# An expert stage rebuilt on 12 packed blocks, seven pairs of weights requested ahead, and four places for the attention's stacks

### What does this kernel compute?

```python
def _moe_forward(x3, gate_w, w_gate_up, w_down, ws_gate_up, ws_down):   # E=32, K=6, C=48, T=1024, h=256
    ...
    topk_w, topk_idx = jax.lax.top_k(probs, K)
    topk_w = topk_w * SCALE
    ...
    pos = jnp.take_along_axis(jnp.cumsum(oh, axis=0) - 1, flat_e[:, None], axis=1)[:, 0]
    valid = pos < C
    slot = jnp.where(valid, flat_e * C + pos, E * C)
    buf = jnp.zeros((E * C + 1, h), x.dtype).at[slot].set(x[tok_idx])
    xb = buf[:E * C].reshape(E, C, h)
    gu = jnp.einsum('ech,ehf->ecf', xb, w_gate_up)
    g, u = jnp.split(gu, 2, axis=-1)
    act = jax.nn.silu(g) * u
    yb = jnp.einsum('eci,eih->ech', act, w_down)
    ...
    out = jnp.einsum('tk,tkh->th', topk_w.astype(x.dtype), y_pairs)
    gu_s = x @ ws_gate_up
    gs, us = jnp.split(gu_s, 2, axis=-1)
    out = out + jax.nn.silu(gs) * us @ ws_down

def _L1_xattn_ref(query, key, value, encoding, Wq, bq, Wk, bk, Wv, bv, Wm, bm):
    ...
    scores = jnp.einsum('bdhn,bdhm->bhnm', q, k) / np.float32(np.sqrt(HD))
    prob = jax.nn.softmax(scores, axis=-1)
    x = jnp.einsum('bhnm,bdhm->bdhn', prob, v)
```

### What was edited?

- Weights: seven pairs are requested before the loop instead of three (four more places, in memory freed from the one-hot and in `XN`); pair k+7 is requested when pair k has been projected up.
- One-hot: kept as 48 columns per expert, in four groups of 8 experts, so that 1,536 slots make 12 turned blocks instead of 16. Two groups are made and indexed before the loop and two within it. The index product gives the token number alone (two columns instead of eight, 64 matmuls for a group); the routing weights are written beside the token rows in DRAM and come with the gather.
- Shared expert: its two products run on DVE, straight from PSUM; two ACT copies and a bias pass go.
- Output of a pair: ACT makes the first bf16 part, DVE the residual, POOL the other two parts; then SP packs the 48 rows of each expert into `Y` by DMA, which the combine waits for.
- Combine: 12 blocks per batch instead of 16; 20 first maxima stand between its matmuls in the last two batches as before.
- Attention: four places for the stacks instead of three; batch b+4 is requested when the scores of batch b are done; key halves of the first two batches are requested before the queries are written.

```diff
-KT0 = E0 * SLOTC // P
+NPR = E0 // 2
+NBLK = E0 * CAP // P
...
+OHG = B * 8 * CAP + 16
...
+AHEAD = 7
...
+NST = 4
...
-        OHT = r2(0, 8192).bitcast(BF16).rearrange("p (k t) -> p k t", k=KT0)
-        Y = r2(8192, 6144).bitcast(BF16).rearrange("p (k s n) -> p k s n", k=KT0, s=3)
...
+        WGX = R1[:, 0:4 * 1408].rearrange("p (s k f) -> p s k f", s=8, k=LB)
+        WDX = R1[:, 5632:5632 + 2048].rearrange("p (s k n) -> p s k n", s=4, k=2)
+        WDN = XN[:, :, :].rearrange("p b l -> p (b l)").rearrange("p (s k n) -> p s k n", s=4, k=2)
...
+        def w_up(k):
+            i = k % AHEAD
+            return WG[:, 2 * i:2 * i + 2] if i < NPAIR else WGX[:, 2 * (i - 3):2 * (i - 3) + 2]
+
+        def w_down(k):
+            i = k % AHEAD
+            if i < NPAIR:
+                return WD[0:HI, 2 * i:2 * i + 2]
+            return WDX[0:HI, 2 * (i - 3):2 * (i - 3) + 2] if i < 5 else WDN[0:HI, 2 * (i - 5):2 * (i - 5) + 2]
...
+        OH = r2(OHG // 2, 2 * OHG).bitcast(BF16).rearrange("p (g n) -> p g n", g=4)
+        OHTS = [r2(OHG // 2 * g, 1536).bitcast(BF16).rearrange("p (k t) -> p k t", k=3) for g in range(4)]
+        YBASE = 5 * OHG // 2
...
+        YT = r2(YBASE + 4608, 4 * YW // 2).bitcast(BF16).rearrange("p (s n) -> p s n", s=4)
...
+        def oh_slots(e, b):
+            a = b * 8 * CAP + CAP * (e % 8)
+            return OH[:, e // 8, a:a + SLOTC]
+
+        def ypieces(k):
+
+            for e in (2 * k, 2 * k + 1):
+                lo = CAP * e
+                while lo < CAP * e + CAP:
+                    hi = min(CAP * e + CAP, lo // P * P + P)
+                    yield SLOTC * (e % 2) + lo - CAP * e, hi - lo, lo // P, lo % P
...
+        KST.append(SA[:, 0:2, :].rearrange("p s n -> p (s n)").bitcast(BF16).rearrange("p (h n) -> p h n", h=NH))
+        QST.append(SHX[:, 0:2048].bitcast(BF16).rearrange("p (h n) -> p h n", h=NH))
...
+            sp.wait_ge(job_act, 8)
+            for k in range(NPAIR, AHEAD):
+                load_up(k)
+                if k < 5:
+                    load_down(k)
+
 
             sp.wait_ge(ln_ok, LN3)
-            sp.dma_start(rows_d.ap()[1:T + 1, :].rearrange("(b s) l -> s b l", b=B), XN[:, :, :])\
-              .then_inc(rows_out, 16)
-
-            for k in range(NPAIR, KT0 + 1):
-                if k < KT0:
-                    sp.wait_ge(gu_pe, k - NPAIR + 1)
-                    load_up(k)
-                if k > NPAIR:
-                    sp.wait_ge(y_pe, k - NPAIR)
-                    load_down(k - 1)
-
-            sp.wait_ge(y_pe, KT0)
+            sp.dma_start(rows_d.ap()[1:T + 1, 0:L].rearrange("(b s) l -> s b l", b=B), XN[:, :, :]).then_inc(rows_out, 16)
+            sp.wait_ge(rows_out, 16)
+            sp.wait_ge(xt_pe, QC)
+            load_down(5)
+            load_down(6)
+            sp.wait_ge(pw_ok, 1)
+            sp.dma_start(rows_d.ap()[1:T + 1, L:RW0].rearrange("(b s) e -> s b e", b=B), EX).then_inc(pw_out, 16)
+
+            def compact(k):
+
+                sp.wait_ge(y_ok, k + 1)
+                for row, n, blk, at in ypieces(k):
+                    sp.dma_start(Y[at:at + n, blk, :], YT[row:row + n, k % 4, :]).then_inc(yc_out[blk], 16)
+
+            for k in range(NPR):
+                if k + AHEAD < NPR:
+                    sp.wait_ge(gu_pe, k + 1)
+                    load_up(k + AHEAD)
+                if k >= 1 and k - 1 + AHEAD < NPR:
+                    sp.wait_ge(y_pe, k)
+                    load_down(k - 1 + AHEAD)
+                if k >= 1:
+                    compact(k - 1)
+            compact(NPR - 1)
+
             sp.dma_start(WA, wa.rearrange("e (k p) r -> p e k r", p=P)).then_inc(ld_ab, 16)
             sp.dma_start(WB, wb.rearrange("e p n -> p e n")).then_inc(ld_ab, 16)
...
+            def kstack(b):
+
+                if b >= NST:
+                    sp.wait_ge(st_pe, UN * (b - NST + 1))
                 else:
                     sp.wait_ge(kst_one, b + 1)
                 for r in range(3):
-                    rows = slice(3 * HD * r, 3 * HD * r + 3 * HD)
-                    for dst, src, part in ((KST, kparts_d, 0), (QST, qparts_d, r)):
-                        sp.dma_start(dst[b % 3][rows, :, :],
...
+                    sp.dma_start(KST[b % NST][3 * HD * r:3 * HD * r + 3 * HD, :, :],
+                                 kparts_d.ap().rearrange("s (d h) (b n) -> (s d) h b n", h=NH, b=B)[:, :, b, :])\
+                      .then_inc(st_in[b % NST], 16)
...
+            def qstack(b):
+
+                if b >= NST:
+                    sp.wait_ge(st_pe, UN * (b - NST + 1))
+                for r in range(3):
+                    sp.dma_start(QST[b % NST][3 * HD * r:3 * HD * r + 3 * HD, :, :],
+                                 qparts_d.ap()[r:r + 3].rearrange("s (d h) (b n) -> (s d) h b n", h=NH, b=B)[:, :, b, :])\
+                      .then_inc(st_in[b % NST], 16)
...
+            sp.wait_ge(kp_out, 16 * QC)
+            kstack(0)
+            kstack(1)
             qout(0)
-            sp.wait_ge(kp_out, 16 * QC)
             sp.wait_ge(qp_out[0], 32)
-            stack(0)
-            stack(1)
+            qstack(0)
+            qstack(1)
             qout(1)
             qout(2)
             maxrow(0)
             sp.wait_ge(qp_out[1], 32)
-            stack(2)
+            for b in (2, 3):
+                kstack(b)
+                qstack(b)
             for b in range(B):
                 if b + 1 < B:
                     maxrow(b + 1)
-                if b + 3 < B:
-                    sp.wait_ge(qp_out[(b + 3) // 2], 32)
-                    stack(b + 3)
                 if b == 0:
                     qout(QC - 1)
+                if b + NST < B:
+                    sp.wait_ge(qp_out[(b + NST) // 2], 32)
+                    kstack(b + NST)
+                    qstack(b + NST)
...
-            pool.wait_ge(kp_out, 16 * QC)
-            def shared(u):
-                n2, f = divmod(u, 3)
-                m = SHF[f][1]
-                pool.wait_ge(sh_th, u + 1)
-                done(pool.tensor_tensor(SGT[0:m, u % 2, :], SGT[0:m, u % 2, :], THS[0:m, u % 2, :], ALU.mult))
-                pool.tensor_tensor(SA[0:m, f, n2 * 512:n2 * 512 + 512], SGT[0:m, u % 2, :], SUP[0:m, u % 2, :],
-                                   ALU.mult).then_inc(sh_act, 1)
-                pool.wait_ge(sh_act, u + 1)
...
             pool.wait_ge(rows_out, 16)
             pool.wait_ge(zrow_out, 16)
-            for k in range(KT0):
+            pool.wait_ge(pw_out, 16)
...
+            def gather(k):
+                pool.wait_ge(ix_ok, k // 4 + 1)
                 if k >= 4:
                     pool.wait_ge(xb_pe, k - 3)
+                    pool.wait_ge(ws_ok, k - 3)
                 pool.indirect_dma_start(XG[:, k % 4, :], None, rows_d.ap(),
                                         bass.IndirectOffsetOnAxis(ap=IX[:, k:k + 1], axis=0))\
                     .then_inc(xg_in[k % 4], 16)
-                if k == 3:
-                    shared(5)
-
-            pool.wait_ge(oht_pe, KT0)
-            pool.wait_ge(ix_pe, 1)
+
+            def wscopy(k):
+
+                pool.wait_ge(xg_in[k % 4], 16 * (k // 4 + 1))
+                pool.tensor_tensor(WH[:, :], XG[:, k % 4, L + 2 * k:L + 2 * k + 2], HM[:, :], ALU.mult).then_inc(wh_ok, 1)
+                pool.wait_ge(wh_ok, k + 1)
+                pool.tensor_tensor(WS[:, k:k + 1], WH[:, 0:1], WH[:, 1:2], ALU.add).then_inc(ws_ok, 1)
+
+            def ysmall(k):
+
+                yt = YT[:, k % 4, :]
+                pool.wait_ge(yr_ok, k + 1)
+                pool.tensor_copy(yt[:, L:2 * L], YR[:, k % 2, :]).then_inc(ym_ok, 1)
+                pool.wait_ge(ym_ok, k + 1)
+                pool.tensor_tensor(yt[:, 2 * L:3 * L], YR[:, k % 2, :], yt[:, L:2 * L], ALU.subtract).then_inc(y_ok, 1)
+
+            for k in range(4):
+                gather(k)
+            wscopy(0)
+            for k in range(NPR):
+                if k + 4 < NPR:
+                    gather(k + 4)
+                if k + 1 < NPR:
+                    wscopy(k + 1)
+                if k >= 1:
+                    ysmall(k - 1)
+            ysmall(NPR - 1)
+            pool.wait_ge(y_ok, NPR)
...
+            def ybig(k):
+
+                act.wait_ge(y_pe, k + 1)
+                act.wait_ge(ws_ok, k + 1)
+                if k >= 4:
+                    act.wait_ge(yc_out[ylastblk(k - 4)], 16 * yparts(ylastblk(k - 4)))
+                act.activation(YT[:, k % 4, 0:L], PS[:, 6 + k % 2, 0:L], ACT.Copy, scale=WS[:, k:k + 1]).then_inc(y0_ok, 1)
...
-            for u in range(2, 6):
-                shared(u)
-
-            pe.wait_ge(rh_ok, 1)
-            for b in range(B):
-                pe.wait_ge(oh_ok, b + 1)
-                for k in range(KT0):
-
-                    last = pe.matmul(PS[:, 0, k * 8:k * 8 + 8],
-                                     OH[:, b, 2 * k:2 * k + 2, :].rearrange("p e c -> p (e c)"),
```

(163 more changed lines are left out.)

184 lines of the change are left out of this document (80 added, 104 removed).

### Where does the old version spend its time?

One profiled execution on the slowest core, in us unless ns is written; L12 is line 12 of the kernel. 1 busy time (PEld: TensorE's weight loads), 2 busy tenths in 40 slices (PEclk: granted clock), 3 DMA queues, 4 the chain that ended last, 5 costly groups with the idle time before them and its releaser, 6 DMA issues.

```text
span 494.2 us, 7223 instructions
## 1 busy us (share of the span) xinstructions
PE 422.6 (86%) x2725; PEld 253.6 (51%) x2725; DVE 293.9 (59%) x601; ACT 166.6 (34%) x288; POOL 154.2 (31%) x221
## 2 busy tenths in 40 slices
PE   0889995869769688699998789889988989899996
PEld 0564443824536344378886544445544545465554
DVE  0588998499917544633547789588857832432212
ACT  1341110133346434200110137457746786311110
POOL 4268998238972210502200210012202222110000
PEclk9999997588859988999999879799979999999999
DMA  7950102200049999550292144255324000000101
GB/s 199 304 158 2 64 32 90 86 1 0 1 124 288 251 258 249 144 171 2 79 159 62 56 96 88 67 98 99 62 39 97 3 4 1 0 1 1 42 1 42
DMA packets 50082, 43.53 MB, mean 88 GB/s; under 512 B 4320, under 2 KB 48768, under 8 KB 50048
## 3 DMA queue, kind: packets, MB, share of 16 engines
q1 hardware_dynamic: 47264, 40.65, 32.0%
q0 software_dynamic: 1056, 2.10, 1.5%
q10 hardware_dynamic: 1728, 0.32, 0.4%
HBM read 36.55 MB, written 6.32 MB: 87 GB/s over the span
## 4 chain that ended last, share of the span: by engine, by line
PE 59%; DMA 16%; DVE 10%; POOL 5%; SPq 4%; ACT 3%; issue 2%; ACTq 1%; DVEq 0%; POOLq 0%
DMA WG<-in_L_ffn_w_gate_up_dram 8%; PE PS L1025 8%; PE PS L1208 6%; DMA R<-qparts_d 6%; PE PS L1171 6%; SPq L342 4%; PE PS L994 4%; PE PS L1067 4%; PE PS L944 3%; PE PS L1052 3%; PE PS L807 3%; PE PS L809 3%; PE PS L808 3%; PE PS L1020 2%; DVE MX L1451 2%
## 5 line engine op out<-in xcount | busy, mean ns | idle before, releaser
L1451 DVE TENSOR_REDUCE MX<-PS 128x2 f32<-128x512 f32 x128 | 84.9, 686 | 24.4 <-PE PS L994 24.3
L693 ACT ACTIVATE R<-PS 128x1024 f32<-128x1024 f32 x64 | 65.4, 1025 | 48.1 <-PE PS L1052 47.9
L994 PE MATMUL PS<-R 72*128 72x256 bf16 x256 | 52.7, 291 | 12.4 <-DMA R<-qparts_d 8.0
L1025 PE MATMUL PS<-R 128*128 128x256 bf16 x384 | 47.0, 275 | 0.0
L1067 PE MATMUL PS<-R 128*32 128x256 f32 x512 | 42.9, 409 | 1.4 <-ACT R L703 1.0
L994 PEld LDWEIGHTS PS<-R 72*128 72x128 bf16 x256 | 19.7, 102 | 43.3 <-DVE MX L1451 19.5
L1052 PE MATMUL PS<-R 75*128 75x256 bf16 x256 | 41.5, 287 | 0.0
L1025 PEld LDWEIGHTS PS<-R 128*128 128x128 bf16 x384 | 37.8, 98 | 5.8
L555 POOL TENSOR_TENSOR X<-X,R 128x256 f32<-128x256 f32 x8 | 5.8, 729 | 107.2 <-ACT R L716 107.2
L420 POOL TENSOR_TENSOR RSB<-RSA,MH 128x2 f32<-128x2 f32 (+2 forms) x20 | 14.2, 711 | 71.7 <-issue 38.5
L944 PE MATMUL PS<-WG,R 128*64 128x352 f32 x128 | 25.2, 517 | 13.1 <-DMA WG<-in_L_ffn_w_gate_up_dram 12.7
(11 more groups left out here) (238 smaller groups left out, 727.6 us busy)
## 6 DMA issues: line engine op xcount, KB each, us to landing
WG<-in_L_ffn_w_gate_up_dram SPq DMA_DIRECT2D x16, 704.0 KB, 12.1
WD<-in_L_ffn_w_down_dram SPq DMA_DIRECT2D x16, 352.0 KB
R<-kparts_d SPq DMA_DIRECT2D x24, 192.0 KB
R<-qparts_d SPq DMA_DIRECT2D x24, 192.0 KB
R<-kpad_d SPq DMA_DIRECT2D x1, 2048.0 KB, 7.8
kparts_d<-SHW SPq DMA_DIRECT2D x4, 384.0 KB, 2.5
qparts_d<-WD SPq DMA_DIRECT2D x4, 384.0 KB, 4.3
CTX<-in_ctx_dram SPq DMA_DIRECT2D x1, 1024.0 KB, 6.7
```

Of the source, the lines that this page charges most:

```text
L693: act.activation(PX[:, G % 4].rearrange("p h m n -> p (h m n)"), PS[:, 2 * (G % 2):2 * (G % 2) + 2, :].rearrange("p a n -> p (a n)"), ACT. ...
L994: last = pe.matmul(PS[:, 4 + H % 2, m * L:m * L + L], QST[b % 3][0:NT, h, m * P:m * P + P], KST[b % 3][0:NT, h, :], start=True, stop=True)
L1025: last = pe.matmul(o, OHT[:, k, b * P:b * P + P], Y[:, k, s, :], start=False, stop=(k == KT0 - 1 and s == 2))
L1451: dve.tensor_reduce(MX[:, H % NH, :], PS[:, 4 + H % 2, :].rearrange("p (m n) -> p m n", m=LB), AX, ALU.max).then_inc(s_max, 1)
```

### What were the times without the change?

| what | value |
|---|---|
| median of 3 runs | 495.93 us (495.64 to 504.11) |
| profiled execution, its own time | 495.98 us |
| its span | 494.2 us, mean granted clock 0.931 |
| PE busy | 422.6 us (86%) |
| DVE, ACT, POOL busy | 293.9, 166.6, 154.2 us |
| stage: routing end to first up-projection | 112.0 to 140.8 us: PE 22.0 busy, POOL 25.0, DMA at 10 GB/s |
| stage: expert loop while the first weights last | 140.8 to 159.7 us: PE 18.9 busy, clock 0.86, 237 GB/s |
| stage: expert loop after that | 159.7 to 213.6 us: PE 40.0 of 53.9 busy, clock 0.94, 213 GB/s |
| stage: combine without and with the first maxima | 213.6 to 251.4 us: PE 37.8 of 37.8; 251.4 to 282.0 us: PE 26.9 of 30.6 |
| stage: attention, 365 to 385 us of it | PE 18.3 of 20, DVE 13.9, clock 0.84 |
| stage: last feed-forward part | 415 to 494 us: PE 71.5 of 79 |
| weight loads | 16 of 704 KB (`WG`) and 16 of 352 KB (`WD`) |

### What happened to the run time?

The edit saved 6.8% of the run time.

The changed kernel takes 467.17 us (median of 4 runs, 461.34 to 469.25), the kernel before 497.88 us (median of 4): a ratio of 0.9322, 95% interval 0.9178 to 0.9467. The profiled execution took 461.34 us, the shortest of the four, its span is 459.5 us (494.2 before).

A forecast was written before the change was run, and what follows sets the result against it. TensorE was taken to be fed late in the loop, with more to gain in combine and attention: 496 - 8 - 10.5 + 2 - 8 is near 471, with the clock 469 us; 8 in 10 between 456 and 483.

The forecast's parts named there:

- the sum: Whole kernel: 496 - 8 (loop) - 10.5 (combine) + 2 (packing tail) - 8 (attention), near 471 us; 469 us with the clock.
- the end of the loop: Expert loop: end near 205 us, 8 us earlier, with two index groups entering (+10 us) and four one-hot turns leaving (-3 us).
- First up-projection at 141 to 147, not earlier: Ahead of the expert loop: shared units of some 16 us and two index groups of 64 matmuls, 0.1 to 0.17 us each.
- The waits for WG should go: Expert loop: three weight waits of about 13.35 us vanish, as only nine pairs' weights follow, 41 us in all.
- The rival of the prediction: Expert loop: GpSimd's work and packing DMAs behind weight loads pace pairs at 5.5 us; about 500 us in all, slower 0.03.
- The combine falls by 10.5 us, plus 2 of tail: Combine: 12 blocks instead of 16 save a quarter of 5.24 us in eight batches; packing Y adds about 2 us.
- plainly on the path: Combine: the 10.5 us saved by fewer blocks was claimed to lie on the path.
- About -8 us in the attention, the clock gives back a little: Attention: earlier stack requests remove five QST waits, 9.3 us; the clock, 0.84 where TensorE waited, takes 471 to 469 us.

### Why the prediction held, and which terms of it did not

The prediction was 469 us (456 to 483); 467.17 us was measured. The range held and each part moved the way that was forecast, but that the sum came within 2 us is luck: its terms were wrong by more, in both directions. By the marks of the two profiles the end of the loop was forecast 8 us earlier and came 16.5 us earlier (213.6 to 197.1); the combine was to give 8.5 us and gave 5.1; the attention was to give 8, and 2 more from the clock, and gave 13.1. The profiles, whose executions took 495.98 and 461.34 us, differ by 34.7 us of span where the sum had 27; the medians differ by 30.7.

**The main cause.** The gain is two stretches of 13 us each, and 5 us of the combine. Ahead of the expert loop 13.2 us went, mostly because GpSimd no longer computes the shared expert's products ahead of the gathers: with these products put back on GpSimd alone, and ACT's passes for them, 9.5 us of them came back (29.6 to 39.1 us) and the kernel took 478.03 us. In the attention 13.1 us went, mostly because a fourth place lets a stack be loaded before TensorE wants it: with three places instead of four, in the order of requests of the kernel before, the stage took 130.3 us instead of 122.0, and five waits for query stacks were back. The loop, where most of the change's code lies, gave 1.5 us (72.7 to 71.2).

**"First up-projection at 141 to 147, not earlier": wrong by 15 us or more.** It started at 125.9 us. The step that failed priced an index product of 64 small matmuls by the mean duration of one, 0.1 to 0.17 us, which made each group 6 us and more. A group took 1.19 us, 19 ns per matmul: the mean duration counts each matmul from its start to its end, and they overlap. The row that the price was taken from shows it: 128 matmuls of a mean of 167 ns were busy 3.7 us in all, 29 ns each. The price of a pipelined group is the time from its first start to its last end.

**"The waits for WG should go": right, but there was less to win, and most of the time was then waited elsewhere.** The prediction took three pieces of about 13 us on the chain before for waits. They are transfers, and TensorE worked through most of them on pairs that had landed (busy 40.0 of the 53.9 us from 159.7 us on); it stood idle for weights 12.7 us in all, in nine waits:

```profile
PE PS L944 <- DMA WG<-in_L_ffn_w_gate_up_dram: 12.7, 9, 1.9
```

The loop from its start was forecast at 58 to 64 us (end near 205) and took 71.2. Weight waits went; ACT waited 15.0 us for packing transfers instead. The rival of the prediction, that packing behind weight loads paces the pairs, thus happened in part: pairs came up to 9.3 us apart, once, and 5.0 to 6.6 us apart twice more. Two holds act together. The one-hot groups within the loop hold TensorE up twice (gaps of 6.2 and 5.8 us between up-projections instead of 3.2), and a pair's output place is not free until its packing, behind weight loads, has landed. With the groups in three parts alone the loop took 72.9 us and waited 24.7 us for packing; with six output places alone 68.3 us, at clock 0.89; with both 58.2 us at clock 0.97, on the same bytes. Leaving out the nine later pairs of weights gave 58.7. That the early gaps make the later requests for weights late, and so crowd them with packing, fits these times but was not shown by itself. A shallower prefetch is no remedy: with a ring of three pairs the loop took 79.6 us.

A packing transfer landed in 2.2 us with no weights under way, 6.0 us on a queue of its own beside them, and 8.0 us behind them in one queue (medians over the loop; in the changed kernel 9.6 us while weights were loading, 2.2 us once the last had landed). In the Trainium skill, the page "DMA: Bandwidth & Descriptors", section "Queues, rings and completion order", says that each transfer engine takes descriptors of a ring in order and that SP's and ACT's queues are separate rings on the same 16 engines, served in turn. The three durations agree with that; how they divide between order and shared engines no run here settles.

**"The combine falls by 10.5 us, plus 2 of tail": it fell by 5.1.** The quarter of the matmuls did go (5.24 to 3.93 us a batch), and the tail did not come: the first batch waited 0.2 us for packing. In the first six batches and their two query projections 6.4 us were kept (42.9 to 36.5) of 7.9, and 1.2 us of the rest is a wait of TensorE ahead of the first query projection; in the last two, where 20 first maxima stand between the matmuls, 1.3 us were lost (25.1 to 26.4). The step that failed there is "plainly on the path": TensorE worked 1.6 us less in the last two batches and waited 3.0 us more (3.7 to 6.6 us). The waits for DVE's maxima in the combine, before, then after:

```profile
PE PS L994 <- DVE MX L1451: 1.9, 2, 1.3
PE PS L1103 <- DVE MX L1587: 4.5, 4, 2.0
```

DVE is no more full there than TensorE (18.8 us busy of 26.4): the two wait for each other, with GpSimd's part of the normalization and the writing of query parts between the maxima. With 48 more matmuls left out of these batches, 5.2 us by their price, the stage took 66.7 us and not less than 62.9, 8.6 us of it at 1.2 GHz, so what the other engines alone would allow that run does not show. Taking work from TensorE where it waits for others gave nothing, and cost clock.

**"About -8 us in the attention, the clock gives back a little": right in kind, low in size.** 8.3 us are the places themselves: with the fourth place TensorE is idle 6.0 us less (9.9 to 3.9) and the same matmuls keep it busy 2.3 us less (120.4 to 118.1), at clock 0.95 instead of 0.93. The stage's waits of 9.3 us for stacks left the list.

**The early key halves** do nothing that can be seen: with them behind the queries the first maximum still found its stack landed.

A term that was not in the sum at all: DVE's routing steps beside GpSimd. Where GpSimd ran the shared products, DVE's scan took 1.67 us and two of its products 1.31 and 1.37; with GpSimd idle they took 0.69, 0.43 and 0.43, 2.8 us less in all. Before, then after:

```profile
L1380 DVE TENSOR_TENSOR_SCAN R<-RM,R 128x256 f32<-128x256 f32 x1 | 1.7, 1672 | 0.0
L1384 DVE TENSOR_TENSOR R<-R 128x256 f32<-128x256 f32 x1 | 1.4, 1367 | 0.0
L1382 DVE TENSOR_TENSOR R<-R 128x256 f32<-128x256 f32 x1 | 1.3, 1306 | 0.0
```

```profile
L1494 DVE TENSOR_TENSOR_SCAN R<-RM,R 128x256 f32<-128x256 f32 x1 | 0.7, 693 | 0.0
L1496 DVE TENSOR_TENSOR R<-R 128x256 f32<-128x256 f32 x1 | 0.4, 425 | 0.0
L1498 DVE TENSOR_TENSOR R<-R 128x256 f32<-128x256 f32 x1 | 0.4, 425 | 0.0
```

With the products put back on GpSimd the same three steps took 1.77, 1.31 and 1.37 us again. In the Trainium skill, "SBUF — State Buffer", section "SBUF: two separate sides", says that a DVE instruction with two SBUF inputs and a GpSimd instruction that reads SBUF lock one port pair against each other for a whole instruction; the trace agrees, with these numbers.

Still open: the other 3.7 of the 13.2 us ahead of the loop (a candidate, not tried alone, is the 7.2 us from 113.9 to 121.4 us that GpSimd spent on splitting the routing weights before the change), and what gave the remaining 4.8 us of the attention's gain. By the profiles these are 3.0 us of idle time of TensorE and 1.8 us of busy time, at clock 0.93 instead of 0.92.

### What carries over to other kernels?

Price a group of small matmuls by its first start and last end, never by the mean duration of one. A transfer on the chain is not a wait: read what the engine stood idle. When transfers that free a buffer share their engines with a deep prefetch, give that buffer more places and a semaphore of its own before prefetching deeper, and look for a second hold before judging the first: here each remedy alone took 3 us or less off the loop, both together 13. A wait of TensorE can cost more than its length where the clock is lower behind it: here an order of requests with one wait of 6.0 us made a stage 24.0 us longer than an order with waits of 2.0 us at most.

### What did the runs show of the hardware that was not expected?

- After one wait of 6.0 us in the run with three places and the last query parts ahead of the stack, TensorE ran at 1.2 GHz for some 45 us although it was busy 15.0 of 15.0 us in two of those stretches. With the other order, and waits of 2.0 us at most, the stage took 24.0 us less (154.3 to 130.3).
- A request for a packing transfer of 72 KB or less held ACT's queue for 0.5 to 0.6 us; for the loop's 40 requests that is an estimated 20 to 24 us, to take away 11.4 us of ACT's waiting.
- DVE took 2.4 to 3.2 times as long for the same instruction beside GpSimd's products (1.67 against 0.69 us, 1.37 against 0.43).
